# A three-stage transformer block with ternary weights: its beginning by halves with tokens first, a shorter norm, stores by quarters

## The edit

The first token half goes out on ScalarE's queue at once, ahead of the small weights, and the second half of w_fc moves to the SP queue; the other token halves of batches 0 and 1 are issued before w_proj. The ternary values of w_fc come from two comparisons on VectorE, (w > half) - (w < -half); ScalarE gives only the absolute sums of its second half. Its scales, `u` and the transposed blocks are worked out by halves, and each half of the first group's tiles waits only for its own blocks. For w_proj, ScalarE takes both sums first and then both signs in place, and VectorE combines them by halves of the columns (`split`). ScalarE runs a small activation on constants at the start. The norm is (x - mean) * rstd in one instruction with two scalars, and `minus_mean` and `shift` are gone. Each output half is stored in two pieces of 256 KB. The slots are placed anew in all three parts of the table. The core of the diff:

```diff
-        -56.6: [("fetch", "A", 0, 0)],
-        -43.6: [("load", "A", 1, 1)],
-        -43.3: [("signs", "A", 0, 0)],
-        -35.3: [("stats", "A", 0, 0), ("factors", "A", 0, 0)],
-        -25.9: [("signs", "A", 0, 1)],
-        -24.9: [("load", "A", 0, 0)],
-        -24.3: [("weights", "A", 0, 0)],
-        -20.6: [("factors", "A", 0, 1)],
-        -16.3: [("norm", "A", 0, 0)],
-        -15.9: [("weights", "A", 0, 1)],
-        -12.6: [("signs", "A", 0, 2)],
-        -12.3: [("weights", "A", 0, 2)],
-        -11.6: [("weights", "A", 0, 3)],
-        -11.3: [("weights", "A", 0, 4)],
-        -9.3: [("turn", "A", 0, 0)],
-        -7.9: [("weights", "A", 0, 5)],
-        -6.6: [("fetch", "A", 0, 1)],
-        -5.6: [("weights", "A", 0, 6)],
-        -5.3: [("stats", "A", 0, 1)],
-        -4.3: [("weights", "A", 0, 7)],
-        -2.9: [("z", "A", 0, 0)],
-        -1.3: [("masks", "A", 0, 0)],
-        -0.9: [("norm", "A", 0, 1)],
-        -0.6: [("stats", "A", 1, 0)],
-        -0.3: [("weights", "A", 0, 8), ("weights", "A", 0, 9)],
-        0.7: [("weights", "A", 0, 10)],
...
+        -38.3: [("stats", "A", 0, 0)],
+        -24.3: [("fetch", "A", 0, 0)],
+        -21.9: [("signs", "A", 0, 0)],
+        -21.3: [("signs", "A", 0, 1)],
+        -19.9: [("norm", "A", 0, 0)],
+        -18.9: [("factors", "A", 0, 0)],
+        -17.6: [("load", "A", 0, 0)],
+        -17.3: [("signs", "A", 0, 2), ("load", "A", 0, 1)],
+        -13.3: [("weights", "A", 0, 0)],
+        -12.3: [("load", "A", 1, 1), ("weights", "A", 0, 1)],
+        -8.6: [("factors", "A", 0, 1)],
+        -8.3: [("turn", "A", 0, 0)],
+        -7.9: [("load", "A", 1, 0), ("factors", "A", 0, 2)],
+        -7.3: [("signs", "A", 0, 3), ("weights", "A", 0, 2), ("split", "A", 0, 0)],
+        -6.3: [("z", "A", 0, 0)],
+        -5.6: [("weights", "A", 0, 3), ("split", "A", 0, 1), ("weights", "A", 0, 4)],
+        -5.3: [("weights", "A", 0, 5)],
+        -4.9: [("masks", "A", 0, 0)],
+        -3.3: [("weights", "A", 0, 6)],
+        -1.9: [("weights", "A", 0, 7)],
+        -0.6: [("stats", "A", 0, 1)],
+        0.1: [("weights", "A", 0, 8)],
+        1.7: [("weights", "A", 0, 9), ("weights", "A", 0, 10)],
+        2.1: [("norm", "A", 0, 1)],
+        3.7: [("fetch", "A", 0, 1)],
+        4.4: [("turn", "A", 0, 1), ("fetch", "A", 0, 2), ("weights", "A", 0, 11)],
+        4.7: [("stats", "A", 1, 0)],
+        6.4: [("z", "A", 0, 1)],
+        6.7: [("norm", "A", 1, 0), ("load", "A", 2, 0)],
...
-            if n < 4:
-                q, k = n // 2, n % 2
+            if n in (2, 5):
+                q = n // 3
+                return [u_nat[:, 4 * q + m, :] for m in range(4)], U[:, q * 512:(q + 1) * 512]
+            if n < 6:
+                q, k = n // 3, n % 3
                 return [fc_in[:, 4 * q + m, k * P:(k + 1) * P] for m in range(4)], fcT[:, k, q * 512:(q + 1) * 512]
-            if n < 6:
-                q = n - 4
-                return [u_nat[:, 4 * q + m, :] for m in range(4)], U[:, q * 512:(q + 1) * 512]
...
-        BLOCK_BANK = [0, 1, 2, 3, 6, 7, 6, 2, 3] + [6] * 5
-        UP_BLOCKS, DOWN_BLOCKS, ALL_BLOCKS = 6, 10, 14
+        BLOCK_BANK = [2, 3, 6] * 3 + [2] + [6] * 4
+        UP_BLOCKS, DOWN_BLOCKS, ALL_BLOCKS = (3, 6), 10, 14
...
                     if s.name == "fetch" and s.number == 0:
-                        fetch(sp, ("u", "v", "fast_b", "gate"))
+                        fetch(sp, ("fc1",))
+                    elif s.name == "fetch" and s.number == 1:
+                        fetch(sp, ("proj", "W1", "b1", "w2", "bc", "b2"))
                     elif s.name == "fetch":
-                        fetch(sp, ("proj", "W1", "b1", "w2", "bc", "b2"))
                         sp.wait_ge(signs_done, 2)
                         fetch(sp, ("Wc",))
-                    elif s.name == "load":
+                    elif s.name == "load" and (s.batch, s.half) != (0, 0):
                         if s.batch == 3:
                             sp.wait_ge(blocks_copied, ALL_BLOCKS)
-                        elif s.batch == 4:
-                            sp.wait_ge(signs_done, 2)
                         else:
-                            wait(sp, stored[s.batch % XN][s.half], 16 * (s.batch // XN))
+                            wait(sp, stored[s.batch % XN][s.half], 32 * (s.batch // XN))
                         sp.dma_start(tokens(s)[:, :, :],
                                      x[s.batch].rearrange("(p c) d -> p c d", p=P)[
                                          :, s.half * GC:(s.half + 1) * GC, :]).then_inc(x_loaded[s.batch % XN][s.half], 16)
                     elif s.name == "land" and s.kind == "D":
-                        wait(sp, added, 2 * (s.group + 1))
-                        sp.dma_start(out[s.batch].rearrange("(p c) d -> p c d", p=P)[
-                                         :, s.half * GC:(s.half + 1) * GC, :],
-                                     tokens(s)[:, :, :]).then_inc(stored[s.batch % XN][s.half], 16)
+                        for h in range(2):
+                            wait(sp, added, 2 * s.group + h + 1)
+                            sp.dma_start(out[s.batch].rearrange("(p c) d -> p c d", p=P)[
+                                             :, s.half * GC + 2 * h:s.half * GC + 2 * h + 2, :],
+                                         tokens(s)[:, 2 * h:2 * h + 2, :]).then_inc(stored[s.batch % XN][s.half], 16)
...
                         nc.gpsimd.tensor_scalar(var_eps[q % 2][:, :], moments[q % 2][:, :, 1], EPS, None, ALU.add)\
                             .then_inc(var_done, 1)
-                        nc.gpsimd.tensor_scalar(minus_mean[q % 2][:, :], moments[q % 2][:, :, 0],
-                                                -1.0, None, ALU.mult).then_inc(mean_done, 1)
-                        wait(pool, mean_done, q + 1)
                         wait(pool, var_done, q + 1)
                         wait(pool, xn_ready, q - 1)
                         nc.gpsimd.tensor_tensor(rstd[q % 2][:, :], var_eps[q % 2][:, :],
                                                 exponent[:, :], ALU.pow).then_inc(rstd_done, 1)
-                        wait(pool, rstd_done, q + 1)
-                        nc.gpsimd.tensor_tensor(shift[q % 2][:, :], minus_mean[q % 2][:, :],
-                                                rstd[q % 2][:, :], ALU.mult).then_inc(shift_done, 1)
...
-            fetch(act, ("fc1",))
+            act.dma_start(X[0][0][:, :, :], x[0].rearrange("(p c) d -> p c d", p=P)[:, 0:GC, :])\
+                .then_inc(x_loaded[0][0], 16)
+            fetch(act, ("u", "v", "fast_b", "gate"))
+            act.wait_ge(memset_done, 3)
+            nc.scalar.activation(idle_out[:, :], exponent[:, :], ACT.Abs).then_inc(idle_done, 1)
             def do(steps):
                 for s in steps:
-                    if s.name == "signs" and s.number < 2:
-                        n = s.number
-                        rows = fc_in[:, n * HT // 2:(n + 1) * HT // 2, :]
-                        act.wait_ge(loaded[f"fc{n}"], 16)
-                        nc.scalar.activation(fc_abs[n][:, :, :], rows, ACT.Abs)
-                        nc.scalar.activation(fc_sign[n][:, :, :], rows, ACT.Sign).then_inc(signs_read, 1)
-                    elif s.name == "signs":
+                    if s.name == "signs" and s.number == 1:
+                        act.wait_ge(loaded["fc1"], 16)
+                        for t in range(HT // 2, HT):
+                            last = nc.scalar.activation(spare[:, t - HT // 2, :], fc_in[:, t, :], ACT.Abs,
+                                                        accum_out=fc_sum[:, t:t + 1])
+                        last.then_inc(sums_done, 1)
+                    elif s.name == "signs" and s.number == 2:
                         act.wait_ge(loaded["proj"], 16)
                         for t in range(KT):
-                            nc.scalar.activation(proj_abs[t], proj_in[:, t, :], ACT.Abs,
-                                                 accum_out=proj_sum[:, t:t + 1])
-                            last = nc.scalar.activation(proj_signs[t], proj_in[:, t, :], ACT.Sign)
-                        last.then_inc(signs_read, 1)
+                            last = nc.scalar.activation(proj_mag[:, t, :], proj_in[:, t, :], ACT.Abs,
+                                                        accum_out=proj_sum[:, t:t + 1])
+                        last.then_inc(sums_done, 1)
+                    elif s.name == "signs" and s.number == 3:
+                        act.wait_ge(sums_done, 2)
+                        for t in range(KT):
+                            last = nc.scalar.activation(proj_in[:, t, :], proj_in[:, t, :], ACT.Sign)
+                        last.then_inc(proj_signed, 1)
...
                         dve.wait_ge(loaded[f"fc{n}"], 16)
-                        then(nc.vector.tensor_reduce(fc_sum[:, t0:t1], fc_in[:, t0:t1, :], AX_X, ALU.add,
-                                                     apply_absolute_value=True))
```

(156 more changed lines are left out.)

79 lines of the change are left out of this document (19 added, 60 removed), and 63 rows, old and new, of the table SLOTS.

## The computation

```python
def bitlinear(x, w):                       # ternary weights, one scale for each row
    scale = clip(mean(abs(w), axis=1, keepdims=True), 1e-5, None)
    tern = clip(round(w / scale), -1, 1)
    return x @ (tern * scale).T

def ffn(x):                                # w_fc 1024x256, w_proj 256x1024, u 1024x16, v 16x256
    h = bitlinear(x, w_fc) + gate * (x @ v.T @ fast_b.T @ u.T)
    return bitlinear(maximum(h, 0) ** 2, w_proj)

def attn(x):                               # W1 256x256, Wc 256x512
    h = tanh(x @ W1.T + b1);  s = h @ w2.T + b2
    e = exp(s - max(s, axis=1))
    ctx = cumsum(e * x, axis=1) / cumsum(e, axis=1)
    return tanh(concat(ctx, x) @ Wc.T + bc)

x = x + 0.5 * ffn(layernorm(x))            # phase A
x = x + attn(layernorm(x))                 # phases B and C
x = x + 0.5 * ffn(layernorm(x))            # phase D
```

## Baseline

| | before |
|---|---|
| time, median of 3 runs | 817.21 us |
| time of the profiled execution | 816.86 us |
| its span | 815.1 us |
| PE busy | 777.5 us (95%) |
| DVE busy | 654.0 us (80%) |
| ACT busy | 561.5 us (69%) |
| POOL busy | 101.5 us (12%) |
| PE busy, 0 to 32 us | 14.47 us |
| PE busy, 32 to 60 us | 27.71 us |
| PE busy, 60 to 808 us | 733.61 us |
| PE busy, 808 to 815.1 us | 1.70 us |
| DMA, first of 40 slices of the span | 235 GB/s |

### One profiled run, no edit

How to read it: one execution, slowest core, us unless ns; L and a number is a source line. 1 busy time by engine, 2 the same in 40 slices (tenths; PEclk the granted TensorE clock), 3 DMA queues, 4 the chain that set the end, 5 groups by cost and what they waited for, 6 DMA issues and landing times.

```text
span 815.1 us, 13733 instructions
## 1 busy us (share of the span) xinstructions
PE 777.5 (95%) x4700; PEld 678.5 (83%) x4700; DVE 654.0 (80%) x1640; ACT 561.5 (69%) x1019; POOL 101.5 (12%) x201
## 2 busy tenths in 40 slices
PE   3899999999999999999999999999999999998996
PEld 2689888888898888988889888888888988887885
DVE  6667978985898859987699867998689898977754
ACT  6777746775777667775677757777587765747774
POOL 1102211110111101101012000211111011110100
PEclk9999999999999999999999999999999999999999
DMA  7210000000200002000010002000000000000001
GB/s 235 85 53 1 1 1 2 1 2 1 78 27 1 1 0 79 27 2 0 24 56 27 1 1 78 27 1 1 1 27 27 1 1 1 27 21 7 27 26 52
DMA packets 8612, 21.00 MB, mean 26 GB/s; under 512 B 2256, under 2 KB 3936, under 8 KB 8544
## 3 DMA queue, kind: packets, MB, share of 16 engines
q1 hardware_dynamic: 8016, 19.62, 6.9%
q10 hardware_dynamic: 528, 0.52, 0.2%
HBM read 11.75 MB, written 8.39 MB: 25 GB/s over the span
## 4 chain that ended last, share of the span: by engine, by line
PE 70%; DVE 15%; issue 5%; ACT 5%; POOL 2%; DMA 2%; SPq 1%; DVEq 0%; ACTq 0%; POOLq 0%
PE bank L1036 22%; PE bank L1021 21%; PE bank L1070 10%; PE bank L1025 5%; PE bank L1055 4%; PE bank L999 4%; DVE xn L831 3%; DVE r2l L849 2%; PE bank L1011 2%; DVE bn L817 2%; ACT r2h L685 2%; DMA X<-in_L_attn_x_dram 2%; DVE fc_in L950 2%; ACT sq L687 2%; DVE ffn L857 1%
## 5 line engine op out<-in xcount | busy, mean ns | idle before, releaser
L1036 PE MATMUL bank<-projT,r2h 128*128 128x256 f32 x1024 | 260.9, 288 | 5.8 <-DVE ffn L857 4.0
L1036 PE MATMUL bank<-projT,r2l 128*128 128x256 f32 x1024 | 257.0, 283 | 0.0
L678 ACT ACTIVATE r<-bank,fc_scale 128x512 f32<-128x512 f32 x256 | 176.3, 689 | 112.6 <-PE bank L1025 111.8
L849 DVE TENSOR_TENSOR r2l<-sq,r2h 128x512 fp32r<-128x512 f32 x256 | 174.0, 685 | 92.7 <-ACT sq L687 91.4
L1036 PEld LDWEIGHTS bank<-projT,r2h 128*128 128x128 f32 x1024 | 194.2, 190 | 23.3 <-DVE r2l L849 8.7
L1021 PE MATMUL bank<-xl,fcT 128*128 128x512 f32 x512 | 202.3, 395 | 0.0
L1021 PE MATMUL bank<-xh,fcT 128*128 128x512 f32 x512 | 202.1, 395 | 0.0
L1036 PEld LDWEIGHTS bank<-projT,r2l 128*128 128x128 f32 x1024 | 195.2, 191 | 7.1
L685 ACT ACTIVATE r2h<-r 128x512 fp32r<-128x512 f32 x256 | 160.6, 628 | 0.0
L687 ACT ACTIVATE sq<-r 128x512 f32<-128x512 f32 x256 | 160.3, 626 | 0.0
L1021 PEld LDWEIGHTS bank<-xl,fcT 128*128 128x128 f32 x512 | 97.0, 189 | 13.0
(11 more groups left out here) (119 smaller groups left out, 1011.6 us busy)
## 6 DMA issues: line engine op xcount, KB each, us to landing
X<-in_L_attn_x_dram SPq DMA_DIRECT2D x16, 512.0 KB, 5.7
out_dram<-X SPq DMA_DIRECT2D x16, 512.0 KB, 2.6
proj_in<-in_L_ffn_w_proj_dram SPq DMA_DIRECT2D x1, 1024.0 KB, 9.0
fc_in<-in_L_ffn_w_fc_dram ACTq DMA_DIRECT2D x1, 512.0 KB, 5.2
fc_in<-in_L_ffn_w_fc_dram SPq DMA_DIRECT2D x1, 512.0 KB, 4.7
X<-in_L_attn_Wc_dram SPq DMA_DIRECT2D x1, 512.0 KB, 3.8
W_in<-in_L_attn_W_dram SPq DMA_DIRECT2D x1, 256.0 KB, 9.1
b1b<-in_L_attn_b_dram SPq DMA_DIRECT2D x1, 128.0 KB, 8.4
```

Source lines behind the costliest of these rows:

```text
L678: nc.scalar.activation(r[t % 3][:, :], work[s.bank][:, :], ACT.Relu, scale=fc_scale[:, s.j:s.j + 1]).then_inc(relu_done, 1)
L849: nc.vector.tensor_tensor(r2l[t % R2][:, :], sq[t % 2][:, :], r2h[t % R2][:, :].bitcast(F32), ALU.subtract).then_inc(r2l_done, 1)
L1036: last = nc.tensor.matmul(acc[c // 2][:, (c % 2) * D:(c % 2 + 1) * D], half[t % R2][:, c * P:(c + 1) * P], projT[:, s.j, :], start=(s.j == ...
```

## Expected

The prediction took the kernel as bound by TensorE, busy 733.6 of 748 us between 60 and 808 us. Beginning 2.6, between 1.0 and end 0.5 sum to 4.1 us, so 817.2 - 4.1 = 813.1 us, range 809.8 to 816.2.

## Measured

New time over old: 0.9866, so faster.

After the change the kernel takes 806.05 us (median of 4 runs, 805.23 to 807.08) where the kernel before took 817.12 us beside it. The ratio is 0.9866, with a 95% interval of 0.9849 to 0.9883: 11 us or 1.3% faster, outside the range that was given. The profiled execution took 805.23 us, with a span of 803.1 us.

What follows compares the result with a forecast made beforehand.

Steps and rivals of the forecast that it cites:

- everything between beginning and end: Short waits in the middle: shorter xn chains were counted as 1.0 us, since moved slots may give some back.
- The norm: Middle, TensorE's 4.5 us of waits for xn in 8 places: two POOL steps fewer take 0.5 us off each chain.
- The beginning: Up to the first product with U: w_proj lands at about 17.4 us, U starts at about 26.2; net 2.6 us.
- The end: Last store, from 811.78 to 815.1 us: sending half of it earlier was counted as 0.5 us.
- The case against it: Start and middle: w_proj after 20 us, U at 29 or later, 2 us of added waits; 819 us, slower 0.09.

## Review

### Why the prediction was wrong

It forecast a gain of 4.1 us, to 813.1 us, and the kernel gained 11.1 us.

**The main cause.** The new places of the steps after the beginning bring most of the gain. Put alone on the kernel before they gave 809.25 us against 816.38 us (ratio 0.9909, interval 0.9895 to 0.9924), which is 7.4 us of 11 by the ratio. No instruction is added or taken away by it. Between the first product with U of group 2 (of 32 groups of 512 tokens, counted from 0) and the last one of the kernel stand the same 4383 products, which would take 706.9 us at 0.232 us for a product of 512 columns, 0.118 us for 256 and 0.1085 us for a transpose of 128. They took 737.5 us before, 729.0 us with the new places and 726.4 us with the short norm added: what TensorE lost from start to start fell from 30.7 to 22.2 and 19.6 us. Places and norm together took 805.97 us, within the noise all of the measured gain.

**Where it was won.** The 8.5 us that the new places alone brought in that stretch of the two traces lie at many products. By the product that came late: the transposes of xn lost 5.6 us before and 3.3 us with the new places, the products with r2h 8.6 and 6.7, those with r2l 6.1 and 5.1, the transposes of the maxima (`crests`) 2.8 and 0.9, the first product with tri 2.9 and 1.0, the product with V 1.0 and nothing; the first products with W1 rose from 0.7 to 2.2 us. None of them carries more than 2.3 us. The view of idle time showed 0.5 us for `crests` before, less than a fifth of what was lost there.

**The step that failed.** The prediction counted 1.0 us for everything between beginning and end, "since the moved slots may give some of it back". It took the 733.6 of 748 us that TensorE is shown busy as time that can't be won, it priced the moved places only as a risk, and only the wait for xn as a gain. Two things show that more was to be had. The profile before lists between 32 and 812 us, besides 4.5 us for xn, 2.4 us of waits for yl and 0.9 for xl; in the last batches these were 1.8 and 0.9 us, and they are gone with the new places (the 4.0 us for ffn hardly moved, 3.7 us after). And shown idle time, 13.7 us from group 2 on, is less than half of the 30.7 us that TensorE lost there, since a product that comes late by less than the shown length of the one before it leaves no gap. Waits of TensorE in the kernel before, 32 to 812 us (us in total, times, longest), the rows named here and above:

```profile
PE bank L1036 <- DVE ffn L857: 4.0, 9, 1.3
PE bank L1077 <- DVE yl L923: 2.4, 3, 1.0
PE bank L1011 <- DVE xl L838: 0.9, 1, 0.9
PE bank L1063 <- DVE crests L888: 0.5, 1, 0.5
```

**The norm** was right in kind and too small by half: two GpSimd steps fewer, 1.0 us forecast for that after a deduction for the moved places, and 2.0 us measured alone (814.65 against 816.38 us, interval of the ratio 0.9966 to 0.9984).

**The beginning** was forecast to bring 2.6 us net, with w_proj landing at 17.4 us, U at 26.2 us and ScalarE setting the chain. The product with U started at 27.48 us. ScalarE's chain was quicker than forecast (w_proj at 16.37 us, z's low part done at 24.64 us), but TensorE, which the forecast's chain leaves out, had transposes of w_fc's second half, u and w_proj in its line until 26.4 us and four `up` products behind them. At group 1 the profiled kernel led by 2.63 us, which looks like the forecast. But 0.89 us of that is there with the old beginning too, once norm and places are new, and the remaining 1.7 us shrink to 0.5 us by group 31. First products with U started at 26.99, 27.48 and 29.04 us in three traces of the new beginning and at 27.98 to 28.95 us in six of the old. Over whole runs, beginning and stores together moved the ratio from 0.9870 to 0.9866, with intervals of 0.0015 and 0.0017 to each side, and the new beginning alone, with norm and places new and stores whole, from 0.9870 to 0.9883: not to be told from nothing. So this term was too high. Why the lead shrinks stays open. Whole stores in place of quarters don't stop it, and it isn't in shown waits: from group 2 on the kernel after takes 1.7 us longer than the one with norm and places alone (728.1 against 726.4 us), with 9.0 and 8.6 us idle.

**The end** was right: 0.5 us forecast, 0.5 us measured from the last product with U to the end (10.67 to 10.17 us, and 10.63 us with whole stores put back).

**The case against it** was w_proj after 20 us, U at 29 us or later and 2 us of new waits in the middle. In the profiled kernel after the change w_proj was there at 16.37 us, and the middle got faster. Parts of the case came up elsewhere: in the trace with whole stores the first product with U started at 29.04 us, behind small weights that landed at 17.21 us, and with the old places kept under the new beginning, norm and stores the kernel took 818.59 us, though 4.0 us of that were lost at the one place where the two tables meet.

**What stays open.** Which of the 140 moved steps carry the 7.4 us. Three waits of about 1 us each in the last batches looked like the carriers. Four moves against them left the kernel at 816.15 us (ratio 0.9996) and seven at 816.59 us (1.0001), as other waits grew or came up at steps near by. About 3 us of the lead come in the first three quarters of the groups and 5.5 us in the last quarter, but no run moved the steps of one part of the table alone, so it isn't shown how much of the new order is needed.

### What to carry to other kernels

When a diff moves most entries of a schedule, price the moves themselves: sum TensorE's lost time from start to start over the whole stretch, since that is the most that a better order can win, and don't read it off idle time. A single wait that was taken out of this full, in-order schedule turned up at other steps in both attempts, and only the new order as a whole was faster. A faster beginning is worth only what is still there at the end of the run.

### What the runs showed of the hardware

- Products of 512 columns are shown 0.39 us long and start every 0.23 us, so a product can be 0.16 us late without a gap. In the kernel before, shown idle time is 13.7 us from the first product with U of group 2 to the last of the kernel, and the time lost from start to start is 30.7 us.
- Transfers of a few KB issued behind a large one on ScalarE's queue landed at 12.88 and 12.99 us in two traces and at 17.21 us in a third with the same beginning, although the last that TensorE needs there (fast_b) was issued by 3.1 us. In the kernel before it was issued by 2.9 us on the SP queue, behind one large transfer of that queue, and had landed by 7.11 us. Seven large transfers were issued in the first 4.7 us beside them after the change; what makes the small ones late isn't shown.
- The same ACT_TABLE_LOAD of 1.28 us ended at 2.57 us before and at 5.23 us after, behind five DMA issues of ScalarE. No cost is seen: ScalarE then waited for w_fc until 9.68 us.
